# Last stage: values from one 1x1 matmul and nine VectorE taps, where three folded matmuls made them

## The edit

The weights `wk` keep only queries and keys (128 columns, not 192). The values come another way. H, `hidden`, is a 1x1 convolution alone: one matmul of 480 columns (5 image rows) straight from `xp` with the block weights `wv`, into `hps`, which has one buffer; 4 a strip, for 10 rows (8 and one on either side) and two image pairs. ScalarE copies `hps` with the hidden bias into `hv` (the side columns are zeroed by GpSimd), and VectorE makes `vsb` from it with 18 instructions of 128x768, nine taps for two image pairs: the first pair TENSOR_SCALAR, which takes in the depthwise bias, the other 16 SCALAR_TENSOR_TENSOR, which multiply by a weight of each partition and add in place. H runs two strips ahead, the taps one. H for strips 0 and 1 and all taps of strip 0 stand ahead of the strips; strips 10 and 11 have no H, strip 11 no taps. The copies of `qps` (`take`) move from VectorE to ScalarE. The bias pass over `x_sb` goes; `residual` becomes a SCALAR_TENSOR_TENSOR that adds the bias too. `load` of strip s waits for the last P of strip s-2, where it waited for its last V. The loop holds eight strips, and three are written out after it. SyncE loads two more constants during the norm.

```diff
-        wk = sb("wk", [KS, 3, 3 * HID])
-        wtmp = sb("wtmp", [KS, 3 * HID])
-        bd = sb("bd", [KS, 3 * HID])
+        wk = sb("wk", [KS, 3, 2 * HID])
+        wtmp = sb("wtmp", [KS, 2 * HID])
+        bd = sb("bd", [KS, 2 * HID])
+        wv = sb("wv", [P, 2, P])
+        tap = sb("tap", [P, TAPS + 2])
...
+            hv = [sbc(f"hv{i}", [P, 2, TR + 2, W + 2]) for i in range(2)]
+            vsb = [sbc(f"vsb{i}", [P, 2, STRIP]) for i in range(2)]
...
-            vps = psum("vps", [P, 512])
+            hps = psum("hps", [P, 512])
...
-                with eng.Fori(0, NSTRIP // 2 - 1) as h:
+                with eng.Fori(0, (NSTRIP - 4) // 2) as h:
                     body(h * 2 + 1, 1, h, False, False)
                     body(h * 2 + 2, 0, h + 1, False, False)
-                body(NSTRIP - 1, 1, NSTRIP // 2 - 1, False, True)
+                for s in range(NSTRIP - 3, NSTRIP):
+                    body(s, s % 2, s // 2, False, s == NSTRIP - 1)
+            def there(s):
+                return not isinstance(s, int) or s < NSTRIP
...
+            @block.gpsimd
+            def _(pool):
+                for i in range(2):
+                    nc.gpsimd.memset(hv[i][:, :, :, 0:1], 0.0).then_inc(edges, 1)
+                    nc.gpsimd.memset(hv[i][:, :, :, W + 1:W + 2], 0.0).then_inc(edges, 1)
+                nc.gpsimd.memset(hv[0][:, :, 0:1, 1:W + 1], 0.0).then_inc(edges, 1)
+                pool.wait_ge(tapped, 2 * TAPS * (NSTRIP - 2))
+                nc.gpsimd.memset(hv[1][:, :, TR + 1:TR + 2, 1:W + 1], 0.0).then_inc(edges, 1)
...
                 def load(s, i, n, first, last):
-                    wait(sp, v_done, s, 4, -4)
+                    wait(sp, qk_done, s, NPP, -NPP)
...
+                def take(s, j):
+                    m = j % 2
+                    wait(act, qk_done, s, NPP, j + 1)
+                    wait(act, spec_done, s, NPP, j - 1)
+                    nc.scalar.copy(qk[m][:, :, :].rearrange("p b n -> p (b n)"), qps[m][:, :]).then_inc(qk_sb, 1)
                 def spectra(s, j):
                     m = j % 2
                     wait(act, spec_done, s, NPP, j + 1)
                     wait(act, mul_done, s, NPP, j - 1)
                     nc.scalar.copy(spec[m][:, :, :, :].rearrange("p a b n -> p a (b n)"), fps[:, :, :]).then_inc(spec_sb, 1)
-                def values(s, v):
-                    wait(act, v_done, s, 4, v + 1)
-                    if v == 0:
-                        wait(act, out_done, s, 2, 0)
-                    nc.scalar.copy(vsb[:, v % 2, HALF * (v // 2):HALF * (v // 2) + HALF], vps[:, 0:HALF]).then_inc(v_sb, 1)
+                def hidden(s, i, u):
+                    a, h = u % 2, u // 2
+                    if not there(s):
+                        return
+                    wait(act, hidden_done, s, 4, u + 1)
+                    if u == 0:
+                        wait(act, tapped, s, 2 * TAPS, -2 * TAPS)
+                    first = 1 if isinstance(s, int) and s == 0 and h == 0 else 0
+                    rows = 4 if isinstance(s, int) and s == NSTRIP - 1 and h == 1 else 5
+                    nc.scalar.activation(hv[i][:, a, 5 * h + first:5 * h + rows, 1:W + 1],
+                                         hps[:, first * W:rows * W].rearrange("p (r c) -> p r c", c=W),
+                                         ACT.Identity, bias=tap[:, TAPS + 1:TAPS + 2]).then_inc(hidden_sb, 1)
                 def body(s, i, n, first, last):
-                    values(s, 0)
-                    values(s, 1)
-                    for j in range(NPP):
-                        spectra(s, j)
-                        if j == 4:
-                            values(s, 2)
-                            values(s, 3)
+                    take(s, 0)
+                    take(s, 1)
+                    hidden(s + 2, i, 0)
+                    spectra(s, 0)
+                    for j in range(2, NPP):
+                        take(s, j)
+                        spectra(s, j - 1)
+                        if j == 3:
+                            hidden(s + 2, i, 1)
+                    hidden(s + 2, i, 2)
+                    spectra(s, NPP - 1)
+                    hidden(s + 2, i, 3)
+                for s in range(2):
+                    for u in range(4):
+                        hidden(s, s, u)
...
+                def taps(s, i, ts):
+                    if not there(s):
+                        return
+                    for t in ts:
+                        dy, dx = t // 3, t % 3
+                        for a in range(2):
+                            if t == 0 and a == 0:
+                                wait(dve, hidden_sb, s, 4, 4)
+                                wait(dve, vo_done, s, NPP, -NPP)
+                                dve.wait_ge(edges, 6 if isinstance(s, int) and s == NSTRIP - 1 else 5)
+                            if t:
+                                wait(dve, tapped, s, 2 * TAPS, 2 * t + a - 1)
+                            at = hv[i][:, a, dy:dy + TR, dx:dx + W]
+                            to = vsb[i][:, a, :].rearrange("p (r c) -> p r c", c=W)
+                            if t == 0:
+                                mm = nc.vector.tensor_scalar(to, at, tap[:, 0:1], tap[:, TAPS:TAPS + 1], ALU.mult, ALU.add)
+                            else:
+                                mm = nc.vector.scalar_tensor_tensor(to, at, tap[:, t:t + 1], to, ALU.mult, ALU.add)
+                            mm.then_inc(tapped, 1)
...
-                def weigh(s, j):
+                def weigh(s, i, j):
                     m = j % 2
                     wait(dve, back_done, s, NPP, j + 1)
-                    wait(dve, v_sb, s, 4, 2 if j < 3 else 4)
                     if j == 0:
+                        wait(dve, tapped, s, 2 * TAPS, 2 * TAPS)
                         wait(dve, out_done, s, 2, 0)
                     nc.vector.tensor_tensor(vo[:, :, P * j:P * j + P], ips[m][:, 0:2 * P].rearrange("p (a n) -> p a n", a=2),
-                                            vsb[:, :, P * j:P * j + P], ALU.mult).then_inc(vo_done, 1)
+                                            vsb[i][:, :, P * j:P * j + P], ALU.mult).then_inc(vo_done, 1)
                 def residual(s, h):
                     wait(dve, out_done, s, 2, h + 1)
                     xv = x_sb[:, ds(s * STRIP + HALF * h, HALF)]
-                    if h == 0 and isinstance(s, int) and s == 0:
-                        dve.wait_ge(biased, 1)
-                    nc.vector.tensor_tensor(xv, ops[:, 0:HALF], xv, ALU.add).then_inc(x_done, 1)
+                    nc.vector.scalar_tensor_tensor(xv, ops[:, 0:HALF], bo[:, 0:1], xv, ALU.add, ALU.add).then_inc(x_done, 1)
                 def body(s, i, n, first, last):
-                    take(s, 0)
                     if not first:
-                        weigh(s + (-1), NPP - 1)
+                        weigh(s + (-1), 1 - i, NPP - 1)
                         residual(s + (-1), 0)
-                    take(s, 1)
+                    taps(s + 1, 1 - i, (0,))
                     if not first:
                         residual(s + (-1), 1)
-                    for j in range(NPP):
+                    taps(s + 1, 1 - i, (1,))
+                    multiply(s, 0)
+                    for j in range(1, NPP):
+                        taps(s + 1, 1 - i, ((), (2,), (3, 4), (5,), (6, 7), (8,))[j])
                         multiply(s, j)
-                        if j + 2 < NPP:
-                            take(s, j + 2)
-                        if j >= 1:
-                            weigh(s, j - 1)
+                        weigh(s, i, j - 1)
                     if last:
-                        weigh(s, NPP - 1)
+                        weigh(s, i, NPP - 1)
                         residual(s, 0)
                         residual(s, 1)
-                nc.vector.tensor_tensor(wk[:, :, :], wk[:, :, :], wtmp[:, :].unsqueeze(1).broadcast_to([KS, 3, 3 * HID]), ALU.mult).then_inc(wk_ready, 1)
+                nc.vector.tensor_tensor(wk[:, :, :], wk[:, :, :], wtmp[:, :].unsqueeze(1).broadcast_to([KS, 3, 2 * HID]), ALU.mult).then_inc(wk_ready, 1)
                 dve.wait_ge(wk_ready, 1)
                 nc.vector.tensor_tensor(wk[:, 1, :], wk[:, 1, :], bd[:, :], ALU.add).then_inc(wk_ready, 1)
-                nc.vector.tensor_scalar(x_sb[:, :], x_sb[:, :], bo[:, 0:1], None, ALU.add).then_inc(biased, 1)
+                taps(0, 0, range(TAPS))
                 strips(dve, body)
...
+                def hidden(s, u, then=None):
+                    a, h = u % 2, u // 2
+                    if then is not None:
+                        may_forward(s + (-2), then)
+                    if not there(s):
+                        return
+                    wait(pe, hidden_sb, s, 4, u)
+                    nc.tensor.matmul(hps[:, 0:5 * W], wv[:, a, :], xp[:, ds(s * TR + 5 * h, 5), 1:W + 1], start=True, stop=True).then_inc(hidden_done, 1)
...
-                    project(s, i, n, 1)
```

(13 more changed lines are left out.)

37 lines of the change are left out of this document (13 added, 24 removed).

## What the kernel has to compute

```python
hidden = _conv(x, w_hidden) + b_hidden[None, :, None, None]                # 1x1, 32 -> 192 channels
dw = _conv(hidden, w_dw, groups=192, padding='SAME') + b_dw[...]           # 3x3 depthwise
q, k, v = jnp.split(dw, 3, axis=1)                                         # 64 channels each
q_fft, k_fft = (jnp.fft.rfft2(t.reshape(B, C, H//8, W//8, 8, 8)) for t in (q, k))
out = jnp.fft.irfft2(q_fft * k_fft, s=(8, 8)).reshape(B, C, H, W)
output = _conv(v * out, w_out) + b_out[None, :, None, None]                # 1x1, 64 -> 32
x = x + output                                                             # input was _gn(x)
```

## The kernel as it stood

| what | us |
|---|---|
| runs | 2107.49, 2129.96, 2134.09 |
| median | 2129.96 |
| span of the profiled execution | 2115.6 |
| last stage in it: first matmul to the end of the span | 1599.0 to 2115.6 |
| one strip of it | 42.41 |
| busy in the span: PE, DVE, ACT, POOL | 1883.8, 1280.4, 1129.5, 737.5 |

### Profiler output for the unedited kernel

The page is one execution under the profiler, slowest core; times in us unless marked ns, Lnnn a source line. Parts: engine busy times, 40 slices in busy tenths (PEclk is TensorE's granted clock), DMA queues, the critical chain, the costliest instruction groups (busy, mean ns, idle before and its releaser), DMA issues. The chain is left out here.

```text
span 2115.6 us, 60272 instructions
## 1 busy us (share of the span) xinstructions
PE 1883.8 (89%) x22133; PEld 1312.7 (62%) x22133; DVE 1280.4 (61%) x2688; ACT 1129.5 (53%) x3617; POOL 737.5 (35%) x671
## 2 busy tenths in 40 slices
PE   5699999999999998279999999768757999999999
PEld 3566666666666666045556655467735777777776
DVE  5178888888888888356788888652462222222222
ACT  2378888888888887266777778400121111111111
POOL 0078787887878876122323333000000000000000
PEclk9889999999999999578999999955778999999999
DMA  4401000000000000565676665250002211121110
GB/s 166 135 19 29 27 28 23 27 28 26 25 26 27 26 25 16 141 164 159 185 186 190 185 191 160 52 98 5 16 15 58 65 46 36 36 62 47 36 36 16
DMA packets 164175, 150.05 MB, mean 71 GB/s; under 512 B 60070, under 2 KB 151340, under 8 KB 163935
## 3 DMA queue, kind: packets, MB, share of 16 engines
q1 hardware_dynamic: 164014, 147.88, 26.3%
HBM read 83.18 MB, written 45.89 MB: 61 GB/s over the span
## 5 line engine op out<-in xcount | busy, mean ns | idle before, releaser
L412 ACT ACTIVATE at_probs<-at_sc,at_nmx 128x196 f32<-128x196 f32 x1152 | 473.8, 424 | 114.1 <-DVE at_nmx L358 114.0
L340 POOL TENSOR_TENSOR at_probs<-at_probs,at_rs 128x784 f32<-128x784 f32 x288 | 430.5, 1495 | 152.6 <-DVE at_rs L363 152.5
L358 DVE TENSOR_REDUCE at_nmx<-at_sc 128x4 f32<-128x784 f32 x288 | 277.7, 964 | 122.3 <-PE at_sc L436 122.3
L447 PE MATMUL at_pt<-at_ident,at_probs 128*98 128x128 f32 x2304 | 311.3, 278 | 40.7 <-DVE at_pts L368 40.1
L447 PEld LDWEIGHTS at_pt<-at_ident,at_probs 128*98 128x98 f32 x2304 | 241.0, 128 | 141.5 <-POOL at_probs L340 78.9
L436 PE MATMUL at_sc<-at_kw,at_qw 32*128 32x196 f32 x2304 | 272.1, 355 | 12.0 <-POOL at_qw L329 8.0
L1247 ACT ACTIVATE dn_mix<-dn_mps 128x432 f32<-128x432 f32 x384 | 182.4, 528 | 119.6 <-PE dn_mps L1142 116.3
L2022 PE MATMUL fc_qps<-fc_wk,fc_xs 99*128 99x128 f32 x1728 | 211.0, 279 | 31.3 <-DMA fc_xs<-in_ones 31.3
L412 ACT ACTIVATION_READ_ACCUMULATOR at_probs<-at_sc,at_nmx 128x1 f32 x1152 | 235.3, 204 | 0.0
L2022 PEld LDWEIGHTS fc_qps<-fc_wk,fc_xs 99*128 99x128 f32 x1728 | 202.1, 194 | 42.0 <-issue 39.1
L436 PEld LDWEIGHTS at_sc<-at_kw,at_qw 32*128 32x128 f32 x2304 | 184.3, 187 | 65.3 <-issue 54.8
(11 more groups left out here) (154 smaller groups left out, 2309.3 us busy)
## 6 DMA issues: line engine op xcount, KB each, us to landing
fc_xs<-fc_xp SPq DMA_DIRECT2D x144, 120.0 KB
dn_slab<-near_image SPq DMA_DIRECT2D x72, 200.0 KB, 4.3
at_vs<-attention_values SPq DMA_DIRECT2D x288, 49.0 KB
dn_offs<-near_maps SPq DMA_DIRECT2D x24, 486.0 KB
near_corners<-dn_split SPq DMA_DIRECT2D x24, 486.0 KB
dn_stack<-near_corners SPq DMA_DIRECT2D x24, 486.0 KB
dn_patch<-near_pixels SPq DMA_DIRECT2D x24, 384.0 KB
attention_values<-ap_vrow SPq DMA_DIRECT2D x21, 256.0 KB, 2.3
```

Of the source, the lines that this page charges most:

```text
L340: nc.gpsimd.tensor_tensor(probs[s][p][:, :, :, :], probs[s][p][:, :, :, :], rs[s][:, 2 * p:2 * p + 2, :].unsqueeze(3).broadcast_to([P, 2, ...
L358: nc.vector.tensor_reduce(nmx[s][:, 2 * p:2 * p + 2, :], sc[p][:, :, 0:2 * NK].rearrange("p b (j k) -> p b j k", j=2), AX.X, ALU.max, nega ...
L412: nc.scalar.activation(probs[s][p][:, b, j, :], sc[p][:, b, NK * j:NK * j + NK], ACT.Exp, bias=nmx[s][:, 2 * p + b, j:j + 1], accum_out=su ...
L447: mm = nc.tensor.transpose(pt[b % 2][0:HK, o:o + P], probs[s][p][:, b % 2, j, HK * c:HK * c + HK], ident[:, :])
```

## On the chip

Faster: a run takes 4.9% less time than it did.

The changed kernel is faster: 2016.14 us in the median (1996.84 to 2076.55, 4 runs) against 2124.32 (2107.49 to 2134.09, 4 runs, the three of above and one taken beside the new kernel). The ratio is 0.9508, its 95% interval 0.9414 to 0.9602, which is 104.5 us less (85 to 124). Some executions of a kernel fall into a slower state, and the ratio leaves out the one that counts as such here, 2076.55. The profiled execution took 1996.84 us, with a span of 1995.0. The forecast was 2039 in a range of 2013 to 2060, with 0.92 on faster: the time lies in the range, 23 us under the forecast.

The account below looks back on a forecast made before the run. TensorE's list of work was taken to bound the last stage. Removing V (-133.4), adding H (+34.0), one wait (+3.6) and a longer start (+5.0) gave -90.8 us off the median 2129.96: 2039, range 2013 to 2060.

Parts of the forecast that it names:

- The bound: Last stage: TensorE's list of work, one step behind the other, is 99% of the chain of waits.
- V, -133.4 us: TensorE's values step, removed from the strips: 4 a strip at 2.78 us, 48 in all, saving 133.4 us.
- rival D: Whole kernel: the values' work was hidden and nothing changes, 2130 us; chance 0.02.
- H, +34.0: TensorE in the strips: 40 added H at 0.85 us each, +34.0 us (32.4 to 40).
- Rival B: TensorE in the strips: H and its wait cost 1.6 us instead of 0.93, +27, 2066 us; chance 0.08.
- The wait ahead of the third H, +3.6: TensorE waits about 0.3 us for piece 4's copied spectra in each of 12 strips: +3.6 us (0 to 12).
- Ahead of the strips, +5.0: Start of the last stage: eight H in turn through one buffer delay the first B, 5.0 us lost (3 to 9).
- The sum: Whole kernel: -133.4 + 34.0 + 3.6 + 5.0 = -90.8 us, taken off the median 2129.96, gives 2039.
- The taps: VectorE in the strips: 1.02 and 0.667 us long, 0.94 apart, costing nothing in the strips.
- what would show it: Listed signs, among them a 35.0 us strip, TensorE busy nearly throughout, VectorE 25 to 27 busy, H 0.85 between starts.
- Rivals A and C: A: VectorE's taps bound strips, 2107, chance 0.05; C: TensorE's clock falls inside strips, four such give 2167, chance 0.03.
- My margin: VectorE in the strips: behind the four taps, a tap could cost up to about 1.4 us before TensorE waits.

Follow-up runs that it names:

- the wait moved: Changed kernel with the wait for piece 4's spectra moved from the third H into B's last part: strip 34.51 us, stage 435.9 for 441.6.
- one tap of nine: Changed kernel with eight of the nine taps left out, only the first kept: strip 35.18 us, stage 441.3, whole run 2049.62.

## Review

### Why the prediction was right, step by step

- **The bound.** TensorE's list set the stage before and sets it now (95.6% of the chain, 34.77 of 35.17 us), as forecast. Both ways of moving VectorE's load show it: a third of its work leaves the strip as it is, 1.7 times the work lengthens it by 5.7 us.
- **V, -133.4 us.** The strip in the loop closes with prices that two runs gave apart from it: 42.41 - 11.12 + 3.22 (each H twice) + 0.67 (the wait moved) = 35.18, and 35.17 was measured. V's time came back in full; rival D fell.
- **H, +34.0.** It is 0.805 us, the low end of 0.81 to 1.0, and 32.2 for 40. The row to go by was that of the first stage's pairs; M's 0.69, scaled by columns, gave too much. Rival B, 1.6 an H with its wait, fell: 0.805, and 0.67 once a strip. What it named, the register address, does seem to show in that one place.
- **The wait ahead of the third H, +3.6.** Right in its place and its releaser, mis-sized: 0.67 us in each of the eight strips of the loop, 0.38 in strips 0 and 9, and about 0.26 in the two without H (31.55 for 42.41 - 11.12 = 31.29), 6.6 in all. I laid it out from F's end to B's end and left out what lies between the copy's end and H's start: 0.11 us in the written-out strips and 0.37 in the loop.
- **Ahead of the strips, +5.0.** Measured 7.6: without V's 5.6 and with one H, B of piece 0 would stand at 30.82 - 5.56 + 0.81 = 26.07 us, and it stands at 33.65. The mechanism was the one named, eight H in single file. Of the two cases that I left open, the clock rising after two H or staying low, it was the second; the first P is at 20.7 where that case said 20.9. Its price of 2.7 us an H came out (2.62 to 2.72 from start to start), but the row that it was read from, 384 columns in 1.28 us, does not show the low level: the windows put the granted clock there at 1.00. The matmuls of the same kind 2 us later take half of that, so the reading was plausible, not shown. I took a point between the two, nearer to the first. The taps of strip 0 were at the limit in neither: one tap of nine moves B by 0.45.
- **The sum.** -133.4 + 32.2 + 6.6 + 7.6 = -87.0 us, against 87.1 measured in the stage and 90.8 forecast. Three terms were off by 2 to 3 us and in part cancelled.
- **The taps.** Durations of 1010 and 671 ns and starts 0.93 us apart (14.95 for sixteen) were forecast at 1.02, 0.667 and 0.94. The Trainium skill (VectorE: DVE Perf Modes, "The TRN2 errata") would have given 957 ns by its rule for float32 with two operands; the row of this three-operand form decides, 53 ns over it. The strip's 23.50 us on VectorE stood in the working as 23.1, but "what would show it" asked for 25 to 27, which was wrong: the busy time counts overlap once.
- **ScalarE.** 12.19 us a strip for 11.9. Its copy of H is 0.66 us, not 0.56; it costs nothing in the strips.
- **Rivals A and C.** Neither came about; both were brought about by doubling the taps. The clock does fall when TensorE waits 1.7 to 3.6 us for VectorE at two places of a strip, but for 3.4 to 10.2 us and not for whole strips. Rival C's price of 32 us a strip was too high by far for waits of that size. That stage is longer than before the change, but its strips of 40.8 us follow VectorE's 39.6, not the clock. My margin, "a tap could cost up to about 1.4 us", was not tested between 0.93 and twice that.
- **The median.** The forecast took the change of the stage off the median, 2129.96 - 90.8. Medians fell by 108 us and the ratio says 104.5 (85 to 124), so the stage's 87.1 lies near the interval's lower end, and that the whole time came 23 us under the forecast owes nothing to the working. The rest isn't the change's work as far as the runs show: over the profiles, 26.8 us come and go at the products along the width, and the stage's start moves by 53 us. That this raised the measured gain is argued, not shown: with the six matmuls in both kernels the medians were 2118.93 and 2030.28, 88.7 us apart, which is the stage's 87, though four runs each spread over 23 and 57 us leave it loose. What sets the clock at the products and in the stretch from 800 to 1000 us stays open, and so does what else moves the start of the last stage.

### What to carry to other kernels

Where one engine's list is the bound, price each step from its start to the next one's and sum over the strips: it gave a change of 87 us in the stage to 4 us, with terms off by up to 3. Look then at what stands ahead of the loop, where steps that were hidden one by one run in single file; here one buffer for eight steps cost 7.6 us, more than a wait in all twelve strips (6.6). Keep the stage's own length apart from the whole time, because the clock level elsewhere in the kernel, which differs from one execution to the next, can be worth a third of the gain.

### What the runs showed that I had not expected

- The same 192 matmuls, TensorE busy for all of it, ran at 1.2 GHz from start to end (56.3 us) in five of nine profiles and at 2.4 GHz (29.5) in four. With six full matmuls of 512 columns ahead of them it was the high level in three of three, which chance alone would give about once in eleven times.
- Eight H, each waiting for the copy of the last, left the clock at 1.2 GHz for 20.6 us with TensorE busy for 15.48 of them. The same H with a second matmul behind each, or over four buffers, had it at 2.4 GHz after some 3 us, so that twice the matmuls took the same time.
- With each tap twice, waits of 1.7 us for VectorE, in otherwise full work, were enough: in most strips the clock was at 1.2 GHz for 3.4 us, 1.5 to 1.9 us behind such a wait.
- The same H behind the same copy starts 0.11 us after the copy's end where its strip is written out, and 0.37 us after it in the loop.
